# Products of zeros on TensorE ahead of two waits in the edge sums of a two-layer graph network

## The edit

A tile of bf16 zeros is set up by VectorE. Before each sums, four products of zeros go into columns 264 to 511 of the bank of that step's sums, which nothing reads; the wait for the bank (`added`) now stands ahead of them and the wait for the weighted rows behind them. Before each turn from the third on, four more go into the same columns of the bank of the turn, behind the wait for that bank (`kept`) and ahead of the wait for the flags; the turn then writes over them.

```diff
+        zeros = sb("_zeros", [128, 128], BF16)
...
+                def fill(bank, n):
+
+                    for _ in range(n):
+                        pe.matmul(bank[0:P, 264:512], zeros[:, 0:P], zeros[:, 0:124].unsqueeze(1).to_broadcast([128, 2, 124]),
+                                  start=True, stop=True)
+
                 def sums(p):
                     slot = slot_of(p) if H == 1 else None
-                    pe.wait_ge(weighed, p + 1)
                     if p >= 2:
                         pe.wait_ge(added, p - 1)
+                    fill(sum_banks[p % 2], 4)
+                    pe.wait_ge(weighed, p + 1)
                     for w in range(BW):
...
                 def turn(p):
-                    pe.wait_ge(marked, p + 1)
                     if p >= 2:
                         pe.wait_ge(kept, p - 1)
+                        fill(turn_banks[p % 2], 4)
+                    pe.wait_ge(marked, p + 1)
                     for w in range(BW):
...
                 k.link(v.tensor_copy(ident[:, :], m.ident[:, :]))
+                k.link(v.memset(zeros[:, :], 0.0))
                 k.link(v.tensor_copy(piece[0], whole))
```

## What the kernel has to compute

```python
e = leaky_relu(a_src[src] + a_dst[dst])
ex = exp(e - segment_max(e, dst)[dst])
denom = segment_sum(ex, dst)
agg = segment_sum(ex[:, None] * xp[src], dst) / denom
```

## Where the time went without the edit

| | |
|---|---|
| profiled execution | 1991.95 us, its span 1990.2 us |
| mean granted TensorE clock | 0.889 of full speed |
| TensorE products busy | 1550.3 us, 78% |
| VectorE busy | 1178.8 us, 59% |
| GpSimd busy | 1107.5 us, 56% |
| first gather, last gather | 68.8 us, 1594.9 us |
| TensorE idle before the sums (L662), layer 1 / layer 0 | 105.6 us / 69.8 us |
| TensorE idle before the turn (L681) | 1.1 us |
| gathers waiting for a free slot (L633) | 10.9 us in 4 waits, longest 3.4 us |

### Profiler output for the unedited kernel

How to read it: one execution, slowest core, us unless ns; L and a number is a source line. 1 busy time by engine, 2 the same in 40 slices (tenths; PEclk the granted TensorE clock), 3 DMA queues, 4 the chain that set the end, 5 groups by cost and what they waited for, 6 DMA issues and landing times. The chain is left out here.

```text
span 1990.2 us, 33759 instructions
## 1 busy us (share of the span) xinstructions
PE 1550.3 (78%) x9363; PEld 1284.5 (65%) x9363; DVE 1178.8 (59%) x3326; ACT 599.4 (30%) x1911; POOL 1107.5 (56%) x1141
## 2 busy tenths in 40 slices
PE   5577888798888958999355777777888766699990
PEld 4345666577765658999334666666666656699990
DVE  7566877665675672112384777777777778511214
ACT  4232222233324522332123223432222216223230
POOL 4577777777770004555444777777777603055540
PEclk9698998998999958999777998999999995599995
DMA  7433333333330075666333333333333301577666
GB/s 140 138 102 96 101 100 97 100 102 100 102 94 1 1 241 179 216 210 210 110 101 92 105 103 106 105 104 102 99 99 100 82 12 61 177 213 214 210 182 201
DMA packets 147982, 244.20 MB, mean 123 GB/s; under 512 B 53354, under 2 KB 83353, under 8 KB 147543
## 3 DMA queue, kind: packets, MB, share of 16 engines
q0 software_dynamic: 48384, 134.19, 24.2%
q1 hardware_dynamic: 97290, 106.27, 18.0%
q10 hardware_dynamic: 2124, 1.54, 0.3%
HBM read 210.48 MB, written 31.21 MB: 121 GB/s over the span
## 5 line engine op out<-in xcount | busy, mean ns | idle before, releaser
L644 POOL DMA_INDIRECT es_rows<-table,eall x784 | 808.7, 1032 | 297.5 <-issue 237.2
L662 PE MATMUL bank<-es_msg,es_one 128*125 128x264 f32 x976 | 266.6, 419 | 105.6 <-DVE es_msg L775 105.6
L662 PE MATMUL bank<-es_rows,es_won 128*125 x976 | 266.8, 420 | 69.8 <-DVE es_won L772 69.7
L662 PEld LDWEIGHTS bank<-es_msg,es_one 128*125 128x125 f32 x976 | 184.3, 199 | 148.8 <-DVE es_msg L775 118.5
L662 PEld LDWEIGHTS bank<-es_rows,es_won 128*125 128x125 f32 x976 | 189.1, 204 | 105.0 <-issue 76.6
L1313 DVE TENSOR_TENSOR ffn_shared<-bank,ffn_b2s 128x256 f32<-128x256 f32 x112 | 47.5, 425 | 331.5 <-PE bank L1180 331.5
L721 ACT ACTIVATE es_oneT<-bank 125x512 bf16<-125x512 f32 x244 | 144.8, 593 | 323.7 <-PE bank L681 313.5
L1211 ACT ACTIVATE ffn_shared<-bank,ffn_b1s 128x128 f32<-128x128 f32 x448 | 128.1, 369 | 325.6 <-PE bank L1170 325.6
L1170 PE MATMUL bank<-ffn_xbT,ffn_w 128*128 128x128 f32 x1792 | 222.4, 278 | 0.0
L765 DVE TENSOR_TENSOR es_one<-nodes,ends 128x500 bf16 (+1 forms) x244 | 164.3, 673 | 84.8 <-issue 84.0
L1170 PEld LDWEIGHTS bank<-ffn_xbT,ffn_w 128*128 128x128 f32 x1792 | 213.3, 195 | 0.1
(11 more groups left out here) (417 smaller groups left out, 2363.6 us busy)
## 6 DMA issues: line engine op xcount, KB each, us to landing
ffn_w<-in_L_ffn_W SPq DMA_DIRECT2D x112, 512.0 KB, 3.5
es_rows<-table,eall POOLq DMA_INDIRECT x784
ffn_w<-in_L_ffn_W SPq DMA_DIRECT2D x2, 4096.0 KB
xrows<-acc SPq DMA_DIRECT2D x10, 560.0 KB
ct_yy<-yrows SPq DMA_DIRECT2D x10, 560.0 KB
ffn_w<-yrows SPq DMA_DIRECT2D x10, 560.0 KB
table<-acc SPq DMA_DIRECT2D x5, 577.5 KB
table<-acc SPq DMA_DIRECT2D x5, 564.4 KB
```

The source lines that it names most:

```text
L644: pool.indirect_dma_start(rows[:, q % R, w, :], None, m.table[H], bass.IndirectOffsetOnAxis(ap=m.eall[:, at:at + 1], axis=0)).then_inc(gat ...
L662: ins = pe.matmul(sum_banks[p % 2][0:P, 0:W], left, right, start=(w == 0), stop=(w == BW - 1))
```

## Timing with the edit

Slower: a run takes 0.66% more time than it did.

The changed kernel takes 2009.36 us (median of 10 runs, 2004.0 to 2011.17) against 1995.85 us for the kernel before (10 runs on the same chips, 1989.97 to 1999.49): a ratio of 1.0066, 95% interval 1.0051 to 1.008, some 13 us slower. The profiled execution took 2003.79 us with a span of 2002.1 us, 11.9 us more than the span of before, at a mean granted clock of 0.915 instead of 0.889.

What follows compares the result with a forecast made beforehand. GpSimd's gathers were taken to set most of the time, with TensorE the bound in late tiles. Lags of 7 to 15 and 6 to 20 us, less 3 us, made 10 to 32 us slower: likeliest 2013 us, range 1998 to 2036.

Steps and rivals of the forecast that it cites:

- GpSimd's gathers set most of the pace: Both edge-sum stages: GpSimd's gathers and issue gaps take 1045.9 us, 4.29 us a step; faster TensorE can't shorten that.
- Price of 0.8 to 1.1 us of TensorE in a step: Each step: eight added products, four of 248 columns at 0.41 to 0.56 us, add 0.8 to 1.1 us of TensorE.
- The late steps of layer 0 need 107 to 115 us where they had 100: Late tiles, 470 to 570 us: 26 steps become TensorE-bound at 107 to 115 us, ending the stage 7 to 15 us later.
- Another 6 to 20 us in the second stage, layer 1: Second stage: fillings exceed the 1.24 us wait by 0.4 to 1 us a pair over the last 15 to 20 pairs.
- what the clock gives back: At the two stage ends: the higher clock gives back perhaps 3 us.
- The strongest way to the other side: Slow 3.66 us sums become 1.96 us, tails shrink a few microseconds, about 1987 us; faster by over 0.2% had chance 0.06.

## Review

### Why the prediction was right, and where it missed

The kernel became 13 us slower (2009.36 against 1995.85 us), as forecast; 2013 us was the likeliest, 1998 to 2036 the range. The main cause is TensorE's own time in the late steps of the first edge-sum stage (layer 0), where it has no waits left to fill. A step is one pair of an edge block and a node tile, and each layer has 122. Products of zeros only there, from step 72 on ahead of the sums and from step 76 on ahead of the turn, a fifth of them all, make the kernel 1.0065 times as long, as much as the whole change (1.0066). With the other four fifths and without these it takes 0.9981 of before.

**GpSimd's gathers set most of the pace, so a faster TensorE can't help much: right.** 784 gathers took 795.9 us plus 234.6 us of issue gaps after, 808.7 and 237.2 us before. Gathering in layer 0 lasted 521.4 us, 524.4 before. Where there is about one step for each gathered block, the products fell into waits: by step 64 the layer was 1.0 us off the schedule of before.

**Price of 0.8 to 1.1 us of TensorE in a step: right, at its lower edge.** A back-to-back step of layer 0 went from 3.08 to 3.87 us. The working took the 0.39 us that the record of four products of 128 columns shows as their price, but the end of such a record is modelled; by the starts, 519.62 and 519.85 us, they cost 0.23 us. Scaled from 128 to 248 columns this is 0.45 us, an estimate that the measured 0.43 us bears out. So the bounds of 0.41 to 0.56 us held, but not from the figure that they were drawn from. For one product of 248 columns the Trainium skill, TensorE: Matmul & The Clock Gate, Back-to-back issue gap, gives columns through 2.4 GHz plus 2.5 ns as the isolated gap at full clock. An estimate by that page is 106 ns, 0.42 us for four, and the trace agrees with 0.43 us from the first product to what follows.

**The late steps of layer 0 need 107 to 115 us where they had 100, a lag of 7 to 15 us: right, near its upper edge.** The late tiles have three steps for two blocks. TensorE had been busy for 91 of 100 us there, and the same 26 steps went from 99.2 to 112.8 us. The tail behind the last gather went from 11.8 to 29.6 us, and the layer from 535.8 to 550.5 us. As the gathers run out, nothing is left under which the lag could hide. With four products a step instead of eight, ahead of the sums or ahead of the turn, the kernel is 1.0011 and 1.0031 times as long as before. The halves add to 0.0042, less than the 0.0066 of both; slack that is used up first would do that, but the intervals (up to 1.0023 and 1.0045) are too wide to show it.

**Another 6 to 20 us in the second stage, layer 1: wrong, nothing was lost there.** The layer took 574.0 us before and 572.4 us after, and the kernel with all of its products and none in the late steps of layer 0 was no slower than before (0.9981). The term was 0.4 to 1 us for each of 15 to 20 pairs of steps, from a row in which every other step waits 1.24 us. That reading holds for three pairs of four, and they did grow from 8.50 to 8.92 us. In every fourth pair TensorE waited 2.57 us instead, and the sums behind this wait ran at half clock, as here, before and then after:

```profile
1543.23 2.00 PE L662 MATMUL bank<-es_msg,es_one 128*125 128x264 f32 x8
1549.09 3.39 PE L662 MATMUL bank<-es_msg,es_one 128*125 128x264 f32 x8 [2.57 <-DVE es_msg L775]
1555.64 2.00 PE L662 MATMUL bank<-es_msg,es_one 128*125 128x264 f32 x8
```

```profile
1554.88 1.95 PE L670 MATMUL bank<-es_msg,es_one 128*125 128x264 f32 x8
1559.87 2.04 PE L670 MATMUL bank<-es_msg,es_one 128*125 128x264 f32 x8 [1.75 <-DVE es_msg L785]
1565.61 1.95 PE L670 MATMUL bank<-es_msg,es_one 128*125 128x264 f32 x8
```

With products of zeros in the wait, 1.75 us of it are left, the sums behind it take 2.04 instead of 3.39 us, and the pair 10.73 instead of 12.41 us. So eight steps lose 1.3 us in three pairs and win 1.7 us in the fourth: between steps 69 and 109 they took 37.7 to 39.1 us before and 37.5 to 37.9 us after. What was mis-sized is thus what the clock gives back, put at 3 us for both stage ends. From step 72 on, what the sums took beyond 2.02 us each fell from 8.0 to 1.5 us in layer 1 and from 6.7 to 3.0 us in layer 0. In the last seven steps of layer 1, besides, TensorE had 1.2 to 2.1 us of idle time before each sums, room for four products. The layer was near its limit, though: with eight products instead of four at each place in layer 1, and none in layer 0, a pair took 10.33 us, TensorE was busy for 100 of 100 us, and the kernel took 2036.08 us against 1995.04 us.

The total was thus right in part by luck. Without the term for layer 1 the sum is 4 to 12 us, below the measured 13.5 us, and only the 6 to 20 us that never came made the sum reach over it.

**The strongest way to the other side, a clock held up over the waits that pays more than the products cost: the mechanism is there, the balance is not.** The mean granted clock rose from 0.889 to 0.915, and sums at half clock, 1.2 GHz, fell from 29 to 9. In layer 1 this paid for the products. In layer 0 a long wait that remains still ends in slow sums: these of the changed kernel, in the timeline, follow their products after 2.62 us of idle.

```profile
516.78 3.69 PE L670 MATMUL bank<-es_rows,es_won 128*125 x8 [2.62 <-DVE es_won L782]
```

Of some 32 us that all sums won, some 21 lay before step 72 of either layer, in stretches that wait for gathers anyhow. Late in layer 0 the clock was high already: the windows before show 0.96 between 470 and 570 us. The Trainium skill, TensorE: Matmul & The Clock Gate, Why this matters for your kernels, advises keeping TensorE free of longer idle gaps between bursts. The trace agrees that activity holds the clock (29 slow sums before, 9 after), and shows that the time it saves is worth something only where TensorE sets the end. The kernel with the late products of layer 0 left out is 0.9981 of before, interval 0.9966 to 0.9996, about 4 us. Its trace shows no stretch to which these 4 us could be assigned (layer 0 534.9 us, layer 1 574.0 us), so where they come from stays open.

### What to carry to other kernels

Before filling an engine's waits, compare its busy time with the pace of the stage in each part of the stage, not on average: the same eight products a step set layer 0 back by 1 us over the first 64 steps and by 14 us over the next 48. In an engine that works in order, a filling ahead of a wait is paid in full whenever the wait is already over, so put it only where waits are the rule (by step number, if nothing else), and leave it out where the engine is busy without a break toward the end of a stage and a lag can't be won back. Read more than one period of a loop before a row is multiplied: here one pair of steps in four behaved unlike the others, and it decided the stage. A clock that rises in the profile is no gain by itself; ask which of the faster instructions lies on the way to the end.

### What the runs showed of the hardware

- A product has a price apart from its columns: four products of zeros with 2 columns delayed the next operation by 0.21 us, four with 248 columns by 0.43 us. So 124 times fewer columns saved only half.
- Products of 2 columns, as many and at the same places, left the mean granted clock at 0.893 (0.889 before, 0.915 with 248 columns) and 24 slow sums of 244. So the number of products alone did not hold the clock, and products of 248 columns did raise it although every operand was zero.
